# Second norm in token-major form and turned back by TensorE; all four projections as three passes of halves

**Profile.** How to read it: one execution, slowest core, us unless ns; L and a number is a source line. 1 busy time by engine, 2 the same in 40 slices (tenths; PEclk the granted TensorE clock), 3 DMA queues, 4 the chain that set the end, 5 groups by cost and what they waited for, 6 DMA issues and landing times.

```text
span 139.6 us, 1807 instructions; the slowest of 8 cores (138.7 to 139.6 us)
## 1 busy us (share of the span) xinstructions
PE 133.5 (96%) x582; PEld 102.7 (74%) x582; DVE 82.6 (59%) x236; ACT 48.3 (35%) x120; POOL 33.4 (24%) x44
## 2 busy tenths in 40 slices
PE   5989999999999999999999999999999999999990
PEld 5745759959899879999699998987665565555540
DVE  0024499215479950465756748998999697202733
ACT  4110542740143034184830455432033818410400
POOL 5221003890018820000200300523206402000050
PEclk9998888888888888888888888888888888888887
DMA  5899999500000000300002013004050101000233
GB/s 103 182 258 276 335 323 349 161 0 0 0 0 2 0 5 16 75 0 0 0 5 44 0 51 65 7 1 106 10 115 0 58 0 58 0 5 0 107 123 115
DMA packets 5888, 10.31 MB, mean 74 GB/s; under 512 B 850, under 2 KB 3704, under 8 KB 5880
## 3 DMA queue, kind: packets, MB, share of 16 engines
q1 hardware_dynamic: 5880, 10.21, 25.3%
HBM read 8.58 MB, written 1.62 MB: 73 GB/s over the span
## 4 chain that ended last, share of the span: by engine, by line
PE 89%; DMA 4%; DVE 3%; SPq 1%; issue 0%; DVEq 0%
PE bank L705 37%; PE bank L814 8%; PE bank L697 8%; PE bank L699 7%; PE bank L698 7%; PE bank L793 7%; PE bank L721 5%; PE bank L746 5%; DMA Wp<-in_tok_W 4%; PE bank L803 1%; SPq L473 1%; PE bank L727 1%; PE bank L739 1%; SPq L474 1%; PE bank L795 1%; DVE qk L570 1%
## 5 line engine op out<-in xcount | busy, mean ns | idle before, releaser
L527 ACT ACTIVATE P<-P,neg_max 98x98 f32<-98x98 f32 (+1 forms) x16 | 6.5, 409 | 24.7 <-DVE neg_max L629 24.7
L705 PE MATMUL bank<-hT,qk 128*128 128x392 f32 x32 | 14.1, 583 | 0.3 <-DVE qk L579 0.3
L705 PE MATMUL bank<-xr,Wr 128*128 128x392 f32 x32 | 13.8, 578 | 0.0
L705 PE MATMUL bank<-xk,Wk 128*128 128x392 f32 x32 | 13.8, 577 | 0.0
L705 PE MATMUL bank<-kk,Wv 128*128 128x392 f32 x32 | 13.2, 577 | 0.0
L793 PE MATMUL bank<-hT,q 128*98 128x98 f32 (+1 forms) x64 | 11.9, 333 | 0.0
L814 PE MATMUL bank<-PT,ht 98*128 98x196 f32 (+1 forms) x64 | 11.7, 342 | 0.0
L814 PEld LDWEIGHTS bank<-PT,ht 98*128 98x128 f32 x64 | 11.3, 222 | 0.2
L705 PEld LDWEIGHTS bank<-kk,Wv 128*128 128x128 f32 x32 | 7.0, 222 | 5.5 <-issue 5.4
L659 DVE SCALAR_TENSOR_TENSOR gate<-gate,bank 128x392 f32<-128x392 f32 x8 | 4.5, 558 | 11.1 <-PE bank L705 11.1
L705 PEld LDWEIGHTS bank<-xk,Wk 128*128 128x128 f32 x32 | 7.0, 222 | 5.4 <-issue 5.4
(11 more groups left out here) (137 smaller groups left out, 281.6 us busy)
## 6 DMA issues: line engine op xcount, KB each, us to landing
pix<-in_x SPq DMA_DIRECT2D x9, 392.0 KB, 7.6
out<-gate SPq DMA_DIRECT2D x8, 196.0 KB, 1.9
pix<-in_x SPq DMA_DIRECT2D x6, 196.0 KB, 5.5
row_y<-stored_line_y SPq DMA_DIRECT2D x3, 392.0 KB, 4.5
Wp<-in_tok_W SPq DMA_DIRECT2D x6, 128.0 KB, 5.9
row_x<-stored_line_x SPq DMA_DIRECT2D x3, 150.1 KB
qk<-in_attn_qk SPq DMA_DIRECT2D x1, 256.0 KB, 6.2
ov<-in_attn_ov SPq DMA_DIRECT2D x1, 256.0 KB, 8.0
```

The lines of the kernel that those rows point to most:

```text
L527: act.activation(P[a % 2][:, i, b], P[a % 2][:, i, b], ACT.Exp, bias=neg_max[a][:, i, h:h + 1], scale=1.0, accum_out=row_sum[a][:, i, h:h ...
L705: mm = pe.matmul(o[:, 0:PAIR], weight[:, c, e], data[:, c, :], start=c == 0, stop=c == DC - 1)
```

**Old kernel.**

| what | value |
|---|---|
| time, median of 2 runs | 141.34 us |
| time of the profiled execution | 141.56 us |
| span of the profiled execution, slowest core (core 4) | 139.6 us |
| spans of the cores | 138.7 to 139.6 us |
| mean granted TensorE clock, core 4 | 0.826 |
| TensorE matmuls (PE) busy | 133.5 us, 96% |
| VectorE (DVE) busy | 82.6 us, 59% |
| ScalarE (ACT) busy | 48.3 us, 35% |
| GpSimd (POOL) busy | 33.4 us, 24% |
| chain that ended last | PE 89%, DMA 4%, DVE 3% |
| f32 matmul records of line 705 | 32 for each of qk, Wr, Wk, Wv |

**Reference program.**

```python
h = patches @ W.T + b + pos
n = layernorm(h)                      # no gain, no bias
scores = where(causal, (n @ qk) @ n.T / 16, -inf)
h = h + softmax(scores) @ n @ ov
x = layernorm(h)                      # the second norm; h here is h2 of the kernel
x_prev = x shifted by one token, zero for the first
xr = mu_r * x + (1 - mu_r) * x_prev
xk = mu_k * x + (1 - mu_k) * x_prev
r = sigmoid(xr @ W_r.T)
k = xk @ W_k.T
h = h + r * (square(relu(k)) @ W_v.T)
```

**Patch.** Three things change in the work. First, the second norm is applied to the token-major copy of h2 that lies in PSUM (`x2_tokens`, scale and shift in one instruction, 98 x 256), and TensorE turns the result back to feature-major (`turn_x2`); the rows of scale and shift, their transfers through memory, `x2_scale` and `x2_shift` are gone, and the previous token's share and the mixing read the turned tile from PSUM. Second, all four projections run split for every pair: high and low parts are made of the four weights and of hT, xr, xk and kk, the parts held once each. Third, xr, xk and kk are held once and gate twice; Wr, Wk and Wv are loaded into the buffer of the embedding's weights; the column means of qk and ov take one matmul each, on a sum of chunks that GpSimd makes. The banks, the assignment of instructions to engines (letters a, v, g: ScalarE, VectorE, GpSimd) and the order on every engine are new throughout.

```diff
-TURNED_X, TURNED_Y = (0,), (3,)
+TURNED_X, TURNED_Y = (0,), ()
+WEIGHTS_SPLIT = {0: (0, 1, 2, 3), 2: (0, 1, 2, 3), 3: (0, 1, 2, 3), 4: (0, 1, 2, 3)}
 CARRIED_X = (1, 2, 3)
-CARRIED_Y = (0, 1, 2)
-HRING = 1
+HT_RING, Q_RING, GATE_RING = 4, 2, 2
+FULL_RING = {"xr": 1, "xk": 1, "kk": 1}
 
...
+    "x2_normal": "aaaaaavvaaaaaaaa", "wp_high": "aavaaa", "wp_low": "vggvvg", "pat_high": "vaaaavaaa", "pat_low": "vvvvggggg",
+    "embed_T": "aavvvavv", "ht_done": "vvavvaaa", "q_done": "avavavvv", "p_normal": "aavaavvavvaaaava",
+    "pt_done": "vvvvvvaaaaaaaaaa", "z_high": "avavavaa", "prev_r": "aaaavaaa", "prev_k": "aaaavaaa", "relu_done": "aaaaaaaa",
+    "kk_done": "aaaaavaa", "result_done": "gvvvgvgv", "ov_high": "a", "ov_low": "g", "added": "gg", "x_row_copied": "a",
+    "x_line_copied": "vvv", "w_high": "a-aaa", "w_low": "v-vgv", "h_high": "vaaavaav", "h_low": "vvggvvvg",
+    "r_high": "aavvavaa", "r_low": "ggggggvg", "k_high": "vvaavava", "k_low": "ggggvvvv", "kk_high": "vavvavaa",
+    "kk_low": "vvgvvvvv",
 }
...
+        chunks_added = sb("chunks_added", [128, 2, D])
-        whole = [sb(name, [128, DC, D]) for name in ("qk", "ov", "Wr", "Wk", "Wv")]
+        whole = [sb(name, [128, DC, D]) for name in ("qk", "ov")] + [Wp_w[:, 2 * g:2 * g + 2, :] for g in range(PG)]
         qk_w, ov_w, Wr_w, Wk_w, Wv_w = whole
         ov_s = split("ov", [128, DC, D])
+        high = {n: sb(f"w{n}H", [128, DC, D], F32R) for n in WEIGHTS_SPLIT}
+        low = {n: sb(f"w{n}L", [128, DC, D], F32R) for n in WEIGHTS_SPLIT}
...
+        hH, hL = split("h", [128, DC, PAIR])
+        xr_s = split("xr", [128, DC, PAIR])
+        xk_s = split("xk", [128, DC, PAIR])
+        kk_s = split("kk", [128, DC, PAIR])
+
+        x2t = [sb(f"x2t{k}", [TT, BLOCKS, D]) for k in range(2)]
+        previous_x = {s: sb(f"previous_{s}", [128, DC, 2, T]) for s in "rk"}
+        xr = [sb(f"xr{k}", [128, DC, PAIR]) for k in range(FULL_RING["xr"])]
+        xk = [sb(f"xk{k}", [128, DC, PAIR]) for k in range(FULL_RING["xk"])]
+        kk = [sb(f"kk{k}", [128, DC, PAIR]) for k in range(FULL_RING["kk"])]
+        gate = [sb(f"gate{k}", [128, DC, PAIR]) for k in range(GATE_RING)]
 
...
+        def chunk_sum(eng, n):
+            eng.wait_ge(w_came[n], 16)
+            eng.tensor_tensor(chunks_added[:, n, :], whole[n][:, 0, :], whole[n][:, 1, :], ALU.add).then_inc(added.sem(0, n), 1)
...
+        def weight_high_part(eng, n):
+            if n == 0:
+                eng.wait_ge(centred[0], DC)
+            elif n == 4:
+                eng.wait_ge(halved, 1)
+            else:
+                eng.wait_ge(w_came[n], 16)
+            copy(eng, high[n][:], whole[n][:]).then_inc(w_high.sem(0, n), 1)
+        def weight_low_part(eng, n):
+            first = WEIGHTS_SPLIT[n][0]
+            if first > 0:
+                eng.wait_ge(*{0: q_made, 2: r_made, 3: k_made, 4: kv_made}[n].done(first - 1, DC - 1))
+            eng.wait_ge(*w_high.done(0, n))
+            subtract(eng, low[n][:], whole[n][:], high[n][:]).then_inc(w_low.sem(0, n), 1)
+        def hidden_high(eng, a, c):
+            eng.wait_ge(*embed_T.done(a, c))
+            if a - 1 in WEIGHTS_SPLIT[0]:
+                eng.wait_ge(*q_made.done(a - 1, DC - 1))
+            copy(eng, hH[:, c, :], hT[a][:, c, :]).then_inc(h_high.sem(a, c), 1)
+        def hidden_low(eng, a, c):
+            eng.wait_ge(*h_high.done(a, c))
+            subtract(eng, hL[:, c, :], hT[a][:, c, :], hH[:, c, :]).then_inc(h_low.sem(a, c), 1)
+        def high_part(eng, a, c, full, parts, made, product, done):
             eng.wait_ge(*made.done(a, c))
-            if a - HRING in pairs:
-                eng.wait_ge(*product.done(a - HRING, DC - 1))
-            copy(eng, tile[a % HRING][:, c, :], full[a % 2][:, c, :]).then_inc(done.sem(a, c), 1)
-
-        def low_part(eng, a, c, full, tile, made, done):
+            if a >= 1:
+                eng.wait_ge(*product.done(a - 1, DC - 1))
+            copy(eng, parts[0][:, c, :], full[a % len(full)][:, c, :]).then_inc(done.sem(a, c), 1)
+        def low_part(eng, a, c, full, parts, made, done):
             eng.wait_ge(*made.done(a, c))
-            o = full[a % 2][:, c, :]
-            subtract(eng, o.bitcast(F32R), o, tile[a % HRING][:, c, :]).then_inc(done.sem(a, c), 1)
+            subtract(eng, parts[1][:, c, :], full[a % len(full)][:, c, :], parts[0][:, c, :]).then_inc(done.sem(a, c), 1)
+        def r_high_part(eng, a, c):
+            high_part(eng, a, c, xr, xr_s, mixed_r, r_made, r_high)
+        def r_low_part(eng, a, c):
+            low_part(eng, a, c, xr, xr_s, r_high, r_low)
+        def k_high_part(eng, a, c):
+            high_part(eng, a, c, xk, xk_s, mixed_k, k_made, k_high)
+        def k_low_part(eng, a, c):
+            low_part(eng, a, c, xk, xk_s, k_high, k_low)
+        def kk_high_part(eng, a, c):
+            high_part(eng, a, c, kk, kk_s, kk_done, kv_made, kk_high)
+        def kk_low_part(eng, a, c):
+            low_part(eng, a, c, kk, kk_s, kk_high, kk_low)
...
-            eng.wait_ge(*turned_h.done(a, j))
-            copy(eng, ht[a][:, 2 * j:2 * j + 2, :], bank("T", a, j)[0:TT, :].rearrange("p (t d) -> p t d", t=2)
+            eng.wait_ge(*stats_x.done(a, 2 * j + 1))
+            if a >= HT_RING:
+                eng.wait_ge(*weighted.done(a - HT_RING, j))
+            copy(eng, ht[a % HT_RING][:, 2 * j:2 * j + 2, :], bank("T", a, j)[0:TT, :].rearrange("p (t d) -> p t d", t=2)
                  ).then_inc(ht_done.sem(a, j), 1)
...
-        def x2_scale(eng, a, c):
-            eng.wait_ge(*h2_done.done(a, c))
+        def x2_tokens(eng, a, t):
+            eng.wait_ge(*shift_y.done(a, 0))
             if a >= 2:
-                eng.wait_ge(*mixed_k.done(a - 2, c))
-                eng.wait_ge(*mixed_r.done(a - 2, c))
-            if a in TURNED_Y:
-                eng.wait_ge(*y_row_turned.done(TURNED_Y.index(a), 0))
-                row = bank("WY", a, 0)[:, 0:PAIR]
-            else:
-                eng.wait_ge(*came(row_y_in, a, TURNED_Y))
-                row = row_y[a % 2][:, 0:PAIR]
-            eng.tensor_tensor(tokens(a, c), by_image(h2T[a][:, c, :]), by_image(row), ALU.mult).then_inc(x2_scaled.sem(a, c), 1)
-        def x2_shift(eng, a, c):
-            eng.wait_ge(*x2_scaled.done(a, c))
-            if a in TURNED_Y:
-                eng.wait_ge(*y_row_turned.done(TURNED_Y.index(a), 1))
-                row = bank("WY", a, 1)[:, 0:PAIR]
-            else:
-                row = row_y[a % 2][:, PAIR:2 * PAIR]
-            eng.tensor_tensor(tokens(a, c), tokens(a, c), by_image(row), ALU.add).then_inc(x2_done.sem(a, c), 1)
-        def previous(eng, a, c, o, factor, product, done):
-            eng.wait_ge(*x2_done.done(a, c))
-            if a >= 2:
-                eng.wait_ge(*product.done(a - 2, DC - 1))
-            else:
+                eng.wait_ge(*x2_turned.done(a - 2, t // 2))
+            o, i = x2t[a % 2][:, t, :], bank("Y", a, t // 2)[0:TT, (t % 2) * D:(t % 2 + 1) * D]
+            scale, shift = rstd_shift[a][:, 0, t:t + 1], rstd_shift[a][:, 1, t:t + 1]
+            (eng.activation(o, i, ACT.Identity, bias=shift, scale=scale) if eng is nc.scalar
+             else eng.tensor_scalar(o, i, scale, shift, ALU.mult, ALU.add)).then_inc(x2_normal.sem(a, t), 1)
+        def previous(eng, a, c, s, factor, mixed, done):
+            eng.wait_ge(*x2_turned.done(a, 1))
+            if a == 0:
                 eng.wait_ge(borders_zero, 2)
                 eng.wait_ge(rest_done, 2)
-            scaled_copy(eng, by_image(o[a % 2][:, c, :]), x2[a % 2][:, c, :, 0:T], factor[:, c:c + 1]).then_inc(done.sem(a, c), 1)
+            else:
+                eng.wait_ge(*mixed.done(a - 1, c))
+            scaled_copy(eng, previous_x[s][:, c, :, 1:T], by_image(bank("U", a, c)[:, 0:PAIR])[:, :, 0:T - 1],
+                        factor[:, c:c + 1]).then_inc(done.sem(a, c), 1)
         def previous_r(eng, a, c):
-            previous(eng, a, c, xr, rest_r, r_made, prev_r)
+            previous(eng, a, c, "r", rest_r, mixed_r, prev_r)
         def previous_k(eng, a, c):
-            previous(eng, a, c, xk, rest_k, k_made, prev_k)
+            previous(eng, a, c, "k", rest_k, mixed_k, prev_k)
+        def kk_free(eng, a, c):
+            if a >= len(kk):
+                eng.wait_ge(*kk_low.done(a - 1, c))
         def relu(eng, a, c):
             eng.wait_ge(*k_made.done(a, c))
-            if a >= 2:
-                eng.wait_ge(*kv_made.done(a - 2, DC - 1))
-            o, i = kk[a % 2][:, c, :], bank("K", a, c)[:, 0:PAIR]
+            kk_free(eng, a, c)
+            o, i = kk[a % len(kk)][:, c, :], bank("K", a, c)[:, 0:PAIR]
             (eng.activation(o, i, ACT.Relu) if eng is nc.scalar else eng.tensor_scalar_max(o, i, 0.0)
              ).then_inc(relu_done.sem(a, c), 1)
...
+                if n >= 2:
+                    for m in range(DC):
+                        sp.wait_ge(*embedded[m].done(0, n - 2))
```

(144 more changed lines are left out.)

167 lines of the change are left out of this document (66 added, 101 removed), and 28 rows, old and new, of the table BANKS.

**After the run.** Run time went down by 6.9%.

The changed kernel takes 131.87 us (median of 11 runs, 131.62 to 132.77); the kernel before took 141.48 us beside it (10 runs, 141.0 to 141.83). The ratio is 0.931 with a 95% interval of 0.929 to 0.933: 9.6 us less. The profiled execution took 131.73 us; its slowest core spans 129.9 us, at a mean granted clock of 0.823.

What follows compares the result with a forecast made beforehand. TensorE was taken to bound the kernel nearly everywhere: 12.8 us less for products, 4.4 more for turning x2 back and 2.5 less for transposes and means give 130.4 us; about 3 us of stalls make 133.4 us, range 129.8 to 138.0.

Steps and rivals of the forecast that it cites:

- the first term: Four projections: 64 products turned from plain f32, 0.80 us each, to split, 0.60 us each; 12.8 us less TensorE work.
- The second term: Turning x2 back: 32 added transposes on TensorE at about 0.14 us each; 4.4 us more.
- The third term: Rows' transposes (pair 3 and the lines) and two of four column-mean matmuls go from TensorE; about 2.5 us less.
- The fourth term: TensorE stalls about 3 us in all, mostly between 85 us and the end, as other engines get more work.
- The way to a slower kernel: Each of 12 handovers of xr, xk and kk waits for high and low parts, about 1.1 us each; 143 us.
- its first sentence: Whole kernel: TensorE bounds it nearly everywhere, busy in every microsecond of both stretches cited, and ends the chain.

**Why the prediction was right, and which of its terms were off.**

The forecast was 133.4 us (129.8 to 138.0) with faster by over 2% as the likely case; the time was 131.87 us, 0.931 of before.

The main cause is the cheaper product. The forecast said that TensorE bounds the kernel, and that 64 projection products would cost 0.60 us as three passes in place of 0.80 us as plain f32, 12.8 us in all. With the products put back to plain f32, and all else of the change kept, cores at a granted clock of 0.82 to 0.83 spanned 141.3 to 141.7 us (medians of four cores each) against 129.6 us for the changed kernel: 12 us. With three passes alone in the kernel before, and no parts made for them, cores at that clock spanned 129.6 to 129.8 us (two cores each) against 139.5. The new norm, the turning back and the new order did not bring the gain at this clock; with plain products and the parts still made, they leave the kernel 2 us slower than before. Most of the gain can be read from the traces as well: TensorE's projections, embedding and product with ov take 11.4 us less on the slowest core (94.4 to 83.0 us), 10.9 us less in the median of the eight cores.

So the first term was a little too large, 12.8 for 11.4 us, or for 12.0 us without the waits in it. It priced every pass at 0.20 us. Of the missing 1.4 us the trace shows 0.7 us in seven first passes of a projection that come behind records of another kind and take 0.29 or 0.30 us, and 0.6 us of waits, behind two passes from which the next step is 0.54 and 0.47 us away.

The second term, 4.4 us for turning x2 back, was too large. It took 0.14 us for a transpose from groups of another shape. The 32 transposes take 3.0 us, and 3.3 us with the 0.10 us that the first pass behind a group takes more; another 0.5 us in front of the last group is waiting. The third term, 2.5 us less for the row transposes and the column means, was nearly right: they take 2.2 us less in the trace.

The fourth term put 3 us of stalls between 85 us and the end. The trace shows about 1.1 us there (the 0.6 and 0.5 us of waits just named), 0.82 us at 104 to 106 us in front of the last turning and 0.27 us at 113 us in front of the products of xr; 0.4 us more came at the end, behind TensorE's last record. The reason given, that VectorE is full, is borne out (9.96 of 10 us from 90 to 110 us): the chain that ended last runs from 88.4 to 105.4 us without TensorE, and 13.1 us of that are VectorE's. TensorE was hardly held up because its own work in that stretch took about as long. What the forecast did not see is that an instruction of VectorE for 98 x 4 values took 1.51 us beside two low parts on GpSimd, where it takes 0.15 us with GpSimd idle; the wait before 105.4 us hangs on it. That the sum came within 1.5 us owes something to luck: the price of the turning and that of the stalls were too high by about 1.4 and 1.5 us, the gains of the passes and of the row transposes by about 0.8 and 0.3 us, and these errors offset each other in part.

The way to a slower kernel, 12 handovers of once-held parts at 1.1 us each, did not happen. In the trace at 0.823 one step, of 0.27 us, waits for such a part; at 1.0 two waits are listed, 0.6 and 0.3 us.

What the forecast did not say is that its first sentence, that TensorE bounds the kernel, holds at the granted clock of its rows, 0.81, alone. On two chips that granted 1.0 in most executions, the same change gains 2.1% (124.24 us against 127.13): three passes there save 0.13 us a product, 8 us in all, and the changed kernel gets only 3.9 us of that over its own form with plain products. The rest goes with the making of the parts: with the parts of three pairs cut to 8 columns the kernel is 3 to 4 us faster (120.29 us). VectorE has become the bound of the feed-forward stage: it is busy for 29.9 of 30 us between 80 and 110 us, and the chain runs from 82 to 106 us without TensorE, 13.5 us of it through VectorE. How much of the 3 to 4 us is VectorE's, and how much that of ScalarE and GpSimd, no run separates.

**What to carry to other kernels.**

Price a change of TensorE's work at the clock that the rows show, and ask whether the next engine's load fits beside the shorter stage: here it fitted, just, at 0.81 (a gain of 6.9%) and did not at 1.0 (2.1%). Three passes of halves beat one f32 product in TensorE's time, but each 128 x 392 chunk of data needs a high part (0.36 to 0.53 us on VectorE or ScalarE in the changed kernel's profile) and a low part (0.55 to 0.66 us on VectorE, 1.04 to 1.13 us on GpSimd). At 0.81 about 1.1 us of TensorE's waits lay behind such parts, and at 1.0 making them took back about half of what the passes save. Look at short instructions of VectorE beside long ones on GpSimd before giving work to GpSimd. To tell a new order from a new price, change the price back and keep the order.

**What the runs showed of the hardware.**

The granted clock went with pairs of cores, and not with the program: in one execution of the changed kernel cores 0, 1 and 4 to 7 had 0.824 to 0.833 and spanned 128.8 to 130.5 us, while cores 2 and 3 had 0.992 and 0.999 and spanned 121.5 and 121.0 us. In 15 of the 83 executions with listed clocks the cores of one die differed by more than 0.1, always by the pairs 0 and 1, 2 and 3, 4 and 5, 6 and 7. The two chips of the experiments granted 1.0 to all eight cores in most executions, of the kernel before too; what made them differ from the comparison of the result, where four cores or more had 0.82 to 0.83 in every execution, is not shown. The Trainium skill, page "TensorE: Matmul & The Clock Gate", Part 1, describes a peak-current limit that takes a whole die to 13/16 of the clock once three of its cores run dense matmuls. The 0.81 of the windows agrees with that ratio; that it takes a whole die does not agree with this execution, where two cores of the first die ran at full clock, and here the measurement decides.

In the kernel of passes alone, at 1.0, TensorE idled for 1.94 to 1.98 us on every core. On four cores the clock then fell: on the slowest, the granted clock of the next 3.7 us was 0.54, mostly the lower of its two levels (1.2 GHz), and eleven passes took 0.33 us each where 0.18 us is usual; then it was 1.0 again. The wait thus cost about 1.7 us beyond its own length there (11 x 0.15), and these four cores span 121.6 to 122.9 us. The other four, with the same wait, kept 1.0 and span 119.3 to 121.2 us. The Trainium skill, page "TensorE: Matmul & The Clock Gate", Part 1, also says that activity releases a default throttle; this trace agrees in that idling came first and the full clock came back after work.

VectorE's product of two inputs of 98 x 4 values took 0.14 to 0.16 us in the four cases in which GpSimd was idle, and 0.45, 0.70, 1.51 and 1.63 us in the four in which GpSimd was making low parts of 128 x 392 (of the changed kernel, at 0.82 and at 1.0); each of these four ended at most 0.03 us behind one of GpSimd's instructions. That the one waits for the other is the reading that fits; no run was made to test it.

A pass of 392 columns takes 0.178 us at 1.0 but half an f32 record takes 0.165 us, while at 0.81 both take 0.20 us. So the split saves less of a product at the full clock (0.13 of 0.66 us) than at 0.81 (0.20 of 0.80 us).
